# Two batch norms and the first graph network of a GNN kernel: statistics from PSUM, joined records, reordered VectorE work

### What is the reference?

```python
# block 0, x is (64, 128, 128): batch, time, feature
h = relu(adj @ (x @ Wg0 + bg0)); h = relu(adj @ (h @ Wg1 + bg1))
for p in 1..4: every p-th row of h <- last state of a p-step LSTM over its window
x = layernorm(x + h)
# block 1, over all 64*128 rows
agg = A_hat @ x                                  # A_hat: adj + I, normalised by degree
h   = relu(batchnorm(agg @ W1.T + b1, g1, be1))  # 256 features
out = batchnorm(h @ W2.T + b2, g2, be2)          # 128 features
return layernorm(x + out)
```

### What was edited?

In the first stage, loads come in another order and the first x in four parts; the degree work of VectorE moves behind iteration 2; before the LSTM starts, VectorE takes `h2_lo`, `z`, `pre` in that order; and each chunk's state is written to `H_hi` and `H_lo` in the next iteration. In both batch norms the records of the first 13 (first half of `hid`) and 11 (`o`) chunks are joined ahead; the last chunk of the second half of `hid` and of `o` is measured in PSUM, with the bias added to its means; and the shift is made in one instruction per feature group from the negated mean. The diff, cut:

```diff
             sp.dma_start(adjT[:, :], adj[1]).then_inc(adjT_in, 16)
             sp.dma_start(wg0[:, :], Wg0).then_inc(wg0_in, 16)
-            for c in range(1, X_SLOTS):
-                load_x(sp, c)
+            load_x(sp, 1)
+            sp.dma_start(cols[:, :], vectors).then_inc(cols_in, 16)
+            load_x(sp, 2)
+            sp.dma_start(adj_sb[:, :], adj[0]).then_inc(adj_in, 16)
...
-            load_x(act, 0)
-            act.dma_start(adj_sb[:, :], adj[0]).then_inc(adj_in, 16)
-            act.dma_start(cols[:, :], vectors).then_inc(cols_in, 16)
+            for b in range(NB):
+                act.dma_start(xs[0][:, b, :], x_v[:, b, :]).then_inc(x_first_in[b], 16)
...
-                if j == 3:
+                if j == 2:
+                    dve.wait_ge(adj_in, 16)
+                    dve.wait_ge(adjT_in, 16)
+                    dve.wait_ge(ident_made, 1)
+                    step(nc.vector.tensor_tensor(a_norm[:, :], adj_sb[:, :], ident[:, :], ALU.add))
+                    step(nc.vector.tensor_tensor(a_normT[:, :], adjT[:, :], ident[:, :], ALU.add))
+                    step(nc.vector.tensor_tensor(a_diag[:, :], a_norm[:, :], ident[:, :], ALU.mult))
+                    nc.vector.reduce_sum(degs[:, 0:1], a_norm[:, :], AX.X)
+                    nc.vector.reduce_sum(degs[:, 2:3], a_diag[:, :], AX.X)
+                    step(nc.vector.reduce_sum(degs[:, 1:2], a_normT[:, :], AX.X))
+                    step(nc.vector.tensor_tensor(degs[:, 3:4], degs[:, 0:1], degs[:, 1:2], ALU.add))
+                    step(nc.vector.tensor_tensor(degs[:, 4:5], degs[:, 3:4], degs[:, 2:3], ALU.subtract))
...
+            def write_state(c):
+                here = slice(c * NB, (c + 1) * NB)
+                by_time = p1_state[c % SLOTS][:, :].rearrange("p (b t) -> p t b", b=NB)
+                dve.wait_ge(p1_state_made, c + 1)
+                nc.vector.tensor_copy(H_hi[:, :, here], by_time).then_inc(p1_hi_out, 1)
+                dve.wait_ge(p1_hi_out, c + 1)
+                nc.vector.tensor_tensor(H_lo[:, :, here], by_time, H_hi[:, :, here].bitcast(F32), ALU.subtract).then_inc(p1_out, 1)
...
+                if lstm is None:
+                    lower_half(at_chunk(j, H2))
+                    z(at_chunk(j, Z2))
+                    pre(at_chunk(j, H1))
+                else:
+                    pre(at_chunk(j, H1))
+                    z(at_chunk(j, Z2))
+                    lower_half(at_chunk(j, H2))
+                if lstm is not None and lstm > 0:
+                    write_state(lstm - 1)
                 if lstm is not None:
                     dve.wait_ge(p1_gates_out, lstm * NG + 3)
                     dve.wait_ge(p1_tanh_out, lstm + 1)
...
-                    nc.vector.tensor_tensor(p1_state[:, :], now[O][:, :], p1_cell_tanh[:, :], ALU.mult).then_inc(p1_state_made, 1)
-                    here = slice(lstm * NB, (lstm + 1) * NB)
-                    by_time = p1_state[:, :].rearrange("p (b t) -> p t b", b=NB)
-                    dve.wait_ge(p1_state_made, lstm + 1)
-                    nc.vector.tensor_copy(H_hi[:, :, here], by_time).then_inc(p1_hi_out, 1)
-                    dve.wait_ge(p1_hi_out, lstm + 1)
-                    nc.vector.tensor_tensor(H_lo[:, :, here], by_time, H_hi[:, :, here].bitcast(F32), ALU.subtract).then_inc(p1_out, 1)
+                    nc.vector.tensor_tensor(p1_state[lstm % SLOTS][:, :], now[O][:, :], p1_cell_tanh[:, :], ALU.mult).then_inc(p1_state_made, 1)
+                if lstm == CHUNKS - 1:
+                    write_state(lstm)
...
-        def batch_norm(dve, count, which, gain, bias, done):
-
-            lo, hi = which[0], which[-1] + 1
-            for n in which:
-                last = nc.vector.bn_aggr(bmv[:, n, :], bst[n][:, :, :].rearrange("p c s -> p (c s)"))
-            last.then_inc(bn_step, 1)
-            dve.wait_ge(bn_root, count // 4 + 1)
+        JOINED = (CHUNKS - 3, 0, CHUNKS - 5)
+
+        def stats_of(n, c):
+
+            at = 6 * c + (3 if c >= JOINED[n] else 0)
+            return bst[n][:, at:at + 6]
+
+        def join_first_chunks(n):
+
+            at = 6 * JOINED[n]
+            nc.vector.bn_aggr(bst[n][:, at + 1:at + 3], bst[n][:, 0:at]).then_inc(first_chunks, 1)
+
+        def first_sums(dve, n, joined):
+            dve.wait_ge(first_chunks, joined)
+            at = 6 * JOINED[n]
+            var = bst[n][:, at + 2:at + 3]
+            nc.vector.tensor_scalar(var, var, float(JOINED[n] * COLS), None, ALU.mult).then_inc(first_chunks, 1)
+
+        def join_last_chunks(n):
+            at = 6 * JOINED[n] if JOINED[n] else 3
+            return nc.vector.bn_aggr(bmv[:, n, :], bst[n][:, at:6 * CHUNKS + 3])
+
+        def add_to_means(n, bias):
+
+            means = stats_of(n, CHUNKS - 1).rearrange("p (n s) -> p n s", s=3)[:, :, 1]
+            return nc.vector.tensor_scalar(means, means, cols[:, bias:bias + 1], None, ALU.add)
+
+        def batch_norm(dve, count, roots, lo, hi, gain, bias, done):
+
+            dve.wait_ge(bn_step, count)
+            nc.vector.tensor_scalar(neg_bmean[:, lo:hi, 0], bmv[:, lo:hi, 0], -1.0, None, ALU.mult).then_inc(bn_step, 1)
+            dve.wait_ge(bn_root, roots)
             nc.vector.reciprocal(brs[:, lo:hi, 0], broot[:, lo:hi, 0]).then_inc(bn_step, 1)
             dve.wait_ge(bn_step, count + 2)
             nc.vector.tensor_tensor(scale[:, lo:hi, 0], brs[:, lo:hi, 0], gain, ALU.mult).then_inc(bn_step, 1)
             dve.wait_ge(bn_step, count + 3)
-            nc.vector.tensor_tensor(mshift[:, lo:hi, 0], bmv[:, lo:hi, 0], scale[:, lo:hi, 0], ALU.mult).then_inc(bn_step, 1)
-            dve.wait_ge(bn_step, count + 4)
-            nc.vector.tensor_tensor(shift[:, lo:hi, 0], bias, mshift[:, lo:hi, 0], ALU.subtract).then_inc(done, 1)
+            for n in range(lo, hi):
+                nc.vector.scalar_tensor_tensor(out=shift[:, n, :], in0=neg_bmean[:, n, :], scalar=scale[:, n, :],
+                                               in1=bias[:, n - lo:n - lo + 1], op0=ALU.mult, op1=ALU.add).then_inc(done, 1)
...
-            pe_busy(agg2_bank[0], 6)
+            pe_busy(agg2_bank[0], 4)
...
-                    act.wait_ge(hid_made, c + 1)
...
-                        last = nc.scalar.activation(hid[h][:, columns(c)], hid_bank[k][h][:, :],
-                                                    ACT.Identity, bias=cols[:, ROW_B1 + h:ROW_B1 + h + 1])
-                    last.then_inc(hid_out, 1)
+                        if c == CHUNKS - 1 and h == HALVES - 1:
+                            continue
+                        act.wait_ge(hid_made, HALVES * c + h + 1)
+                        nc.scalar.activation(hid[h][:, columns(c)], hid_bank[k][h][:, :],
+                                             ACT.Identity, bias=cols[:, ROW_B1 + h:ROW_B1 + h + 1]).then_inc(hid_out, 1)
...
-            act.wait_ge(bn_step, 1)
+            act.wait_ge(bn_step, HALVES)
             nc.scalar.activation(broot[:, 0:2, 0], bmv[:, 0:2, 1], ACT.Sqrt, bias=eps[:, 0:1]).then_inc(bn_root, 1)
-            act.wait_ge(bn1_done, 1)
+            act.wait_ge(bst_out, HALVES * CHUNKS)
+            nc.scalar.activation(hid[1][:, columns(CHUNKS - 1)], hid_bank[(CHUNKS - 1) % SLOTS][1][:, :],
+                                 ACT.Identity, bias=cols[:, ROW_B1 + 1:ROW_B1 + 2]).then_inc(hid_out, 1)
+            act.wait_ge(bn1_done, HALVES)
             for c in range(CHUNKS):
                 second_pass(c)
-            act.wait_ge(bn_step, 5)
+            act.wait_ge(bn_step, HALVES + 4)
             nc.scalar.activation(broot[:, 2:3, 0], bmv[:, 2:3, 1], ACT.Sqrt, bias=eps[:, 0:1]).then_inc(bn_root, 1)
+            act.wait_ge(last_o_seen, 1)
+            nc.scalar.activation(o_all[:, columns(CHUNKS - 1)], o_bank[(CHUNKS - 1) % SLOTS][:, :],
+                                 ACT.Identity, bias=cols[:, ROW_B2:ROW_B2 + 1]).then_inc(o_out, 1)
...
+            def last_hidden():
+                c = CHUNKS - 1
+                dve.wait_ge(hid_made, HALVES * CHUNKS)
+                nc.vector.bn_stats(stats_of(1, c), hid_bank[c % SLOTS][1][:, :]).then_inc(bst_out, 1)
+                dve.wait_ge(bst_out, HALVES * CHUNKS)
+                add_to_means(1, ROW_B1 + 1).then_inc(b1_added, 1)
+                dve.wait_ge(first_chunks, 2)
+                join_last_chunks(0).then_inc(bn_step, 1)
+                dve.wait_ge(b1_added, 1)
+                join_last_chunks(1).then_inc(bn_step, 1)
+
+            def last_outputs():
+                c = CHUNKS - 1
+                dve.wait_ge(o_made, CHUNKS)
+                nc.vector.bn_stats(stats_of(2, c), o_bank[c % SLOTS][:, :]).then_inc(last_o_seen, 1)
+                dve.wait_ge(last_o_seen, 1)
+                add_to_means(2, ROW_B2).then_inc(ost_out, 1)
+                dve.wait_ge(first_chunks, 4)
+                dve.wait_ge(ost_out, CHUNKS)
+                join_last_chunks(2).then_inc(bn_step, 1)
...
+                stats = at_chunk(j, STATS)
+                if stats == JOINED[0]:
```

(116 more changed lines are left out.)

### What does the profiler show before the change?

The page is one execution under the profiler, slowest core; times in us unless marked ns, Lnnn a source line. Parts: engine busy times, 40 slices in busy tenths (PEclk is TensorE's granted clock), DMA queues, the critical chain, the costliest instruction groups (busy, mean ns, idle before and its releaser), DMA issues.

```text
span 431.9 us, 6044 instructions
## 1 busy us (share of the span) xinstructions
PE 412.1 (95%) x2009; PEld 322.3 (75%) x2009; DVE 347.5 (80%) x776; ACT 300.5 (70%) x559; POOL 117.9 (27%) x200
## 2 busy tenths in 40 slices
PE   8899999997999999999999999999988999999992
PEld 7688788875878889999998788777855665444792
DVE  2379998898897779778787666899987998588896
ACT  3376676676768668586766555864779998687297
POOL 2444400000000000000000000133676775598482
PEclk9999999999999999999999999999999999999998
DMA  5322211000000000000000000001102220000055
GB/s 187 114 97 99 74 56 42 2 0 2 0 1 2 0 2 0 0 2 1 2 0 0 2 0 2 1 16 34 49 24 68 80 73 2 0 1 2 11 186 194
DMA packets 8606, 15.41 MB, mean 36 GB/s; under 512 B 1152, under 2 KB 2048, under 8 KB 8576
## 3 DMA queue, kind: packets, MB, share of 16 engines
q1 hardware_dynamic: 7200, 12.39, 8.8%
q0 software_dynamic: 656, 2.10, 1.3%
q10 hardware_dynamic: 720, 0.55, 0.4%
HBM read 10.83 MB, written 4.19 MB: 35 GB/s over the span
## 4 chain that ended last, share of the span: by engine, by line
PE 61%; ACT 17%; DVE 17%; issue 4%; DVEq 0%; POOL 0%; ACTq 0%; POOLq 0%
PE bank L525 9%; PE bank L527 8%; PE bank L526 8%; PE bank L888 6%; PE bank L537 5%; PE bank L539 5%; PE bank L538 5%; ACT hid L960 4%; ACT x L750 3%; ACT normed L750 3%; PE bank L348 2%; PE bank L343 2%; PE bank L337 2%; DVE p_state L459 2%; DVE H_hi L463 2%
## 5 line engine op out<-in xcount | busy, mean ns | idle before, releaser
L581 ACT ACTIVATE gate<-bank,gate_bias 128x512 f32<-128x512 f32 (+1 forms) x182 | 114.6, 668 | 50.3 <-PE bank L539 50.2
L799 POOL TENSOR_TENSOR h_sum<-H_hi,H_lo 128x512 f32<-128x512 f32 x16 | 21.6, 1357 | 236.4 <-DVE H_lo L643 229.1
L525 PE MATMUL bank<-H_hi,w_hi 128*128 128x512 f32 (+1 forms) x182 | 71.2, 391 | 3.9 <-ACT p_gate L375 1.9
L527 PE MATMUL bank<-H_hi,w_lo 128*128 128x512 f32 (+1 forms) x182 | 70.5, 388 | 0.0
L526 PE MATMUL bank<-H_lo,w_hi 128*128 128x512 f32 (+1 forms) x182 | 70.5, 388 | 0.0
L611 DVE TENSOR_TENSOR cell_in<-gate,gate 128x512 f32<-128x512 f32 (+1 forms) x32 | 21.5, 672 | 35.7 <-ACT gate L581 35.7
L537 PE MATMUL bank<-state_hi,w_hi 128*128 128x512 f32 (+1 forms) x128 | 49.0, 383 | 0.0
L539 PE MATMUL bank<-state_hi,w_lo 128*128 128x512 f32 (+1 forms) x128 | 48.8, 381 | 0.0
L538 PE MATMUL bank<-state_lo,w_hi 128*128 128x512 f32 (+1 forms) x128 | 48.7, 380 | 0.0
L587 ACT ACTIVATE cell_tanh<-cell 128x512 f32<-128x512 f32 (+1 forms) x50 | 30.5, 610 | 19.5 <-DVE cell L621 17.7
L525 PEld LDWEIGHTS bank<-H_hi,w_hi 128*128 128x128 f32 x182 | 34.2, 188 | 12.0 <-ACT p_gate L375 2.3
(11 more groups left out here) (117 smaller groups left out, 880.0 us busy)
## 6 DMA issues: line engine op xcount, KB each, us to landing
xr<-in_x_dram SPq DMA_DIRECT2D x16, 256.0 KB, 2.7
xs<-in_x_dram SPq DMA_DIRECT2D x15, 256.0 KB, 2.7
out_dram<-normed SPq DMA_DIRECT2D x15, 256.0 KB, 2.0
w_nat<-in_Wih_dram POOLq DMA_DIRECT2D x4, 256.0 KB, 3.0
w_nat<-in_Whh_dram POOLq DMA_DIRECT2D x3, 256.0 KB, 3.1
xs<-in_x_dram ACTq DMA_DIRECT2D x1, 256.0 KB, 3.2
w1T<-in_W_dram POOLq DMA_DIRECT2D x1, 128.0 KB, 2.7
w2T<-in_W_dram POOLq DMA_DIRECT2D x1, 128.0 KB, 3.1
```

What stands on the lines that cost most here:

```text
L525: nc.tensor.matmul(ps, w_hi[p - 1][0][:, g, :], in_hi, start=True, stop=False)
L527: last = nc.tensor.matmul(ps, w_lo[p - 1][0][:, g, :], in_hi, start=False, stop=step == 0)
L581: nc.scalar.activation(gate[x][g][:, 0:n], gate_bank_of(x, g)[:, 0:n], FUNCS[g], bias=gate_bias[:, j:j + 1]).then_inc(gates_out[x], 1)
```

### How fast was the old version?

| what | value |
|---|---|
| median of 3 runs | 433.36 us (432.9 to 433.7) |
| the profiled execution's own time | 433.71 us |
| its span in the profile | 431.9 us |
| PE busy | 412.1 us (95%) |
| DVE busy | 347.5 us (80%) |
| ACT busy | 300.5 us (70%) |
| POOL busy | 117.9 us (27%) |
| chain that ended last | PE 61%, ACT 17%, DVE 17%, issue 4% |

### What was predicted before the run?

The prediction took TensorE or VectorE to set the first graph network's iterations and VectorE the two batch norms. Savings of 1.6 + 1.3 + 1.6 + 0.8 = 5.3 us gave 428.0 us, range 425.8 to 430.2 us.

### Faster or slower?

Change in run time: -1.3%.

The changed kernel takes 428.12 us (427.63 to 428.40, four runs), against 433.22 us for the kernel before beside it. The ratio is 0.9873, with a 95% interval of 0.9858 to 0.9889.

What follows compares the result with a forecast made beforehand.

Steps and rivals of the forecast that it cites:

- Startup: Start of the first graph network: taking the sums in TensorE's order removes nearly all its waiting for z, 1.6 us.
- The degree work fills idle VectorE time: First graph network: the degree work moved behind iteration 2 fills idle VectorE time; no size of its own given.
- In between TensorE is busy back to back and nothing is gained: First graph network, between startup and the last chunks: TensorE is busy without gaps, so no gain.
- Last chunks: End of the first network: writing the state one chunk later removes VectorE's 0.77 us tanh waits in two chunks; 1.3 us counted.
- The strongest way to the other side: First network: state copies and degree work collide with GpSimd's weight splitting, a microsecond in each of seven iterations, 435 us; slower 0.02.
- First norm: First batch norm: second half measured in PSUM without waiting for ScalarE, shorter first-half aggregation, shift step removed; 1.6 us.
- Second norm: Second batch norm: 0.75 us addition gone, shorter aggregation, a step less, an addition to means; 1.0 us, 0.8 counted for filler.

### Why was the prediction right in the sum, and where its steps missed?

The forecast was 428.0 us and the time 428.12 us. The cause of the outcome is waiting taken off TensorE's path at three places: in the first network's startup and its later iterations, where TensorE waited for VectorE's sums, and at the two norms. In the spans 4.0 us of 5.9 come from the first network and 2.1 from the norms. (0.33 us of the 4.0 lie ahead of the first H1, in a stretch that took 6.85 and 7.51 us in two executions of the changed kernel: spread, not gain.) With the norms changed alone the kernel took 431.53 us against 433.66 us; the other 3 us of the medians came with the first network.

- Startup, forecast 1.6 us. TensorE makes H2, Z2, H1 in this order and VectorE took their sums in the reverse order. Measured from the first H1 to H2 of the third chunk the change gained 1.41 us, by two terms that were mis-sized in opposite directions. The order alone was worth 2.05 us, more than the waits' 0.49 and 1.12 us: of two kernels with the old loads, the one with the old order took 16.70 us for this stretch and the one with the new order 14.65 us. The other term is the new wait of the next point. And the larger wait was not for `z`, as forecast: the trace put it down to `h_lo`, which stood last in the old order and has to read the bank before the next H2 may write it. The kernel before, in its timeline:

```profile
18.23 1.13 PE L337 MATMUL bank<-adjT,z 128*128 128x128 f32 x8 [1.12 <-DVE h_lo L454]
```

- "The degree work fills idle VectorE time" was true of the degree work (the stretch to H2 of the third chunk takes 14.65 us with it ahead of the first chunk and 14.68 us with it behind iteration 2), and missed what moved with it. The transpose of `a_half` went one iteration later, into the one where TensorE may not go on before `a_hatT` is made: a new wait of 0.44 us, which costs 0.7 us of the stretch in all. With the transpose one iteration earlier the stretch took 14.68 us instead of 15.37, and the kernel 427.90 us, against 428.88 us for the changed kernel beside it; of this 1.0 us the stretch explains 0.7, and most of the rest lies ahead of the first H1, where executions differ.
- "In between TensorE is busy back to back and nothing is gained" failed. The trace before already shows TensorE waiting there, 0.43 us. Between H2 of chunk 2 and of chunk 7 the change gained 0.90 us. With each chunk's state written at once, and the rest of the change kept, 0.75 us of it was lost again. The kernel before shows how, in its timeline:

```profile
34.84 1.27 POOL L287 TENSOR_TENSOR w_lo<-w_nat,w_hi 128x512 fp32r<-128x512 f32 x1
34.88 1.78 DVE L459 TENSOR_TENSOR p_state<-p_gate,p_cell_tanh 128x512 f32<-128x512 f32 x1
...
47.05 0.69 DVE L459 TENSOR_TENSOR p_state<-p_gate,p_cell_tanh 128x512 f32<-128x512 f32 x1 [0.51 <-ACT p_cell_tanh L387]
47.10 1.78 POOL L287 TENSOR_TENSOR w_lo<-w_nat,w_hi 128x512 fp32r<-128x512 f32 x1
47.78 1.58 DVE L463 CAST H_hi<-p_state 128x512 fp32r<-128x512 f32 x1
...
52.95 0.69 DVE L459 TENSOR_TENSOR p_state<-p_gate,p_cell_tanh 128x512 f32<-128x512 f32 x1
53.00 1.13 PE L337 MATMUL bank<-adjT,z 128*128 128x128 f32 x8 [0.43 <-DVE h_lo L454]
```

  VectorE waited 0.51 us for the tanh, and its copy to `H_hi` took 1.58 us beside GpSimd's splitting, against 0.72 us in the next iteration. That made the next `h_lo` late, and TensorE with it. Writing the previous chunk's state first takes the tanh's time off VectorE's round; the copies are still stretched in the changed kernel, but its TensorE has no wait from 20.01 to 53 us. The Trainium skill, page "GPSIMD Engine Reference", section "Key points", says that GpSimd shares its SBUF interfaces with VectorE, with contention where VectorE's instruction runs in a 2-port mode or has two SBUF inputs. The trace agrees for two inputs: the state's product that began beside GpSimd's subtraction took 1.78 us (34.88), the one with GpSimd idle 0.69 us (52.95). In which mode the 1.58 us copy ran, with its one input, no run shows.
- Last chunks, forecast 1.3 us: 0.87 us up to the second LSTM input and 0.53 us from there to the first state product, 1.4 us together. In the 0.87 us TensorE lost a wait of 0.34 us for `h_lo`, and its wait for ScalarE's gates at the end of the stretch shrank from 1.91 to 1.42 us. With the state written at once the 0.87 us were lost in full; what of the 0.53 us hangs on it stays open, as TensorE's clock fell in that run.
- The strongest way to the other side, collisions with GpSimd that add a microsecond per iteration, did not come to pass for TensorE. VectorE was held up: in the changed kernel the subtraction for `H_lo` took 1.96 us in two iterations, against 1.07 us with GpSimd idle. But TensorE did not wait for it, and those iterations got shorter.
- First norm, forecast 1.6 us: 1.62 us, and the same 4.25 us in every kernel that has it. All of it lies ahead of the square root, which starts 2.28 us behind the end of the first pass instead of 3.89. From there to the scaled `hid` it is 1.11 us instead of 1.12, so the shift made in one instruction per feature group gave nothing here. Which of the steps ahead of the root carries how much was not tried one by one.
- Second norm, forecast 0.8 us: 0.49 us. VectorE begins to scale the outputs 0.86 us earlier, counted from the end of the second pass (2.99 us instead of 3.85). TensorE is then still in its filler. The timeline after:

```profile
396.00 1.88 PE L302 MATMUL bank<-x,ident 128*128 128x512 f32 x4
397.71 1.05 PE L967 MATMUL bank<-ident,hid 128*128 128x128 f32 x8
```

  Before, TensorE waited 0.33 us for the scaled outputs at this place; now it goes on at once, as the filler's end sets it. The forecast held 0.2 us back for this, and it took 0.37 us. That a shorter filler gives it back was not tried.

So the sum came out nearly exact because the missed gain in the middle (0.9 us) and the larger worth of the order were offset by the new wait, the second norm and the spread of single executions. That they cancel to 0.1 us is luck.

### What carries over to other kernels?

An engine that serves several stages of a pipeline should take their results in the order in which they are made; the reverse order cost 2 us in a few iterations here. When a step is moved, look at every wait that hangs on it: the transpose of one small matrix, one iteration later, gave back a third of that. And a serial joint shortened by one engine is worth only what the next one is free to take, which here was set by a filler of fixed length.

### What did the runs show of the hardware?

With each chunk's state written at once, and the rest of the change kept, the kernel took 431.23 us, 3.1 us more than the changed kernel, and the stretches where VectorE then held TensorE up explain 1.6 us. Most of the rest was TensorE's granted clock, which fell to 0.51 (1.2 GHz) behind a wait of 1.88 us: eight products from 102.95 to 106.47 us, 0.43 us apart, where they stand 0.24 us apart at full clock. With the norms changed alone, TensorE waited 1.87 us at the same point of the program and the clock stayed at 1.00; so did it in the kernel before, after 1.91 us. The first of these waits in the timeline:

```profile
105.00 0.50 PE L539 MATMUL bank<-H_hi,w_hi 128*128 128x512 f32 x1 [1.87 <-ACT p_gate L377]
```

The windows around it; columns: stretch and its us, busy us of each engine with instructions, then granted clock, DMA share, GB/s.

```profile
103.00:106.00 3.00, 1.13 (x5) 0.85 (x5) 2.61 (x4) 1.95 (x4) 0.00 (x0) 1.00 0.00 0
106.00:109.00 3.00, 2.68 (x11) 1.81 (x11) 2.16 (x4) 2.54 (x5) 0.00 (x0) 1.00 0.00 0
```

The second wait, in the kernel before:

```profile
104.92 0.50 PE L525 MATMUL bank<-H_hi,w_hi 128*128 128x512 f32 x1 [1.91 <-ACT p_gate L375]
```

So waits of equal length were priced differently, by 1.4 us. What decides it is not shown. It need not be the program: the five executions with the state written at once all had a mean granted clock of 0.990 or 0.991, but of 22 executions of the kernel before beside the experiments, eight had 0.992 to 0.994 and took 434.6 to 435.6 us, and fourteen had 0.995 to 0.997 and took 432.7 to 433.9 us. The medians of these two groups also lie 1.4 us apart. None of the eight was profiled, so where their clock fell is open. The Trainium skill, page "TensorE: Matmul & The Clock Gate", section "What's actually happening", tells of two rates, 1.2 and 2.4 GHz, chosen by how busy TensorE has been; the trace agrees on the two rates, with 0.51 and 1.00.
